# Taylor attention stage: scores computed once and kept in fp32, orders of three engines shifted by a round

**Profiler page.** The page is one execution under the profiler, slowest core; times in us unless marked ns, Lnnn a source line. Parts: engine busy times, 40 slices in busy tenths (PEclk is TensorE's granted clock), DMA queues, the critical chain, the costliest instruction groups (busy, mean ns, idle before and its releaser), DMA issues.

```text
span 697.7 us, 7494 instructions
## 1 busy us (share of the span) xinstructions
PE 597.7 (86%) x3125; PEld 205.7 (29%) x3167; DVE 377.1 (54%) x529; ACT 247.7 (36%) x261; POOL 29.1 (4%) x27
## 2 busy tenths in 40 slices
PE   5445989898999898998978998895876999999997
PEld 4201213242222342212332222252222233433332
DVE  2876756446756355756356755347986666400001
ACT  1663554424554414554415554412002554200000
POOL 1300000200000100000000000110000000000000
PEclk9656999999999998999979999997998999999999
DMA  9880000000000000000000000000000000000000
GB/s 364 349 340 0 1 1 0 1 1 1 0 1 1 0 1 1 1 0 1 1 1 0 1 0 1 1 1 0 0 1 0 1 0 1 1 0 1 1 0 31
DMA packets 3041, 19.33 MB, mean 28 GB/s; under 512 B 320, under 2 KB 320, under 8 KB 960
## 3 DMA queue, kind: packets, MB, share of 16 engines
q1 hardware_dynamic: 2864, 17.83, 6.5%
q10 hardware_dynamic: 144, 1.03, 0.4%
HBM read 18.33 MB, written 0.52 MB: 27 GB/s over the span
## 4 chain that ended last, share of the span: by engine, by line
PE 68%; DVE 19%; ACT 6%; issue 4%; DMA 2%; POOL 1%; POOLq 0%; DVEq 0%; ACTq 0%
PE PROD L604 14%; PE PROD L823 8%; PE X L823 8%; PE S L616 8%; PE X L596 7%; DVE X L1019 5%; DVE aB L1243 4%; PE X L784 3%; ACT big L356 3%; PE X L787 3%; PE X L495 2%; PE M L582 2%; DMA big<-in_adjT 1%; DVE big L1006 1%; DVE nadj L1127 1%
## 5 line engine op out<-in xcount | busy, mean ns | idle before, releaser
L1019 DVE SCALAR_TENSOR_TENSOR X<-wB,v,aB 128x1024 f32<-128x1024 f32 x128 | 161.5, 1289 | 71.5 <-ACT big L356 70.1
L356 ACT ACTIVATE big<-X,v 128x1024 f32<-128x1024 f32 x128 | 137.4, 1112 | 155.0 <-PE X L596 154.5
L604 PE MATMUL PROD<-big,Wh 128*64 128x512 f32 x512 | 130.9, 631 | 3.6 <-ACT big L356 3.3
L596 PE MATMUL X<-nadj,bigI 128*128 128x512 bf16 x234 | 68.6, 391 | 27.6 <-DVE X L1019 24.7
L616 PE MATMUL S<-big,onesf 128*32 128x512 f32 x512 | 68.2, 605 | 5.3 <-ACT big L356 5.3
L604 PEld LDWEIGHTS PROD<-big,Wh 128*64 128x64 f32 x512 | 31.1, 139 | 84.9 <-ACT big L356 45.7
L784 PE MATMUL X<-nadj,bigI 128*128 128x512 bf16 x120 | 39.7, 409 | 13.3 <-DVE aB L1243 8.7
L596 PEld LDWEIGHTS X<-nadj,bigI 128*128 128x128 bf16 x256 | 16.4, 98 | 102.8 <-DVE X L1019 65.0
L1243 DVE TENSOR_TENSOR aB<-aB,X 128x1024 f32<-128x1024 f32 x32 | 39.1, 1221 | 4.7 <-PE X L787 3.8
L787 PE MATMUL X<-wB 96*128 96x512 bf16 (+1 forms) x128 | 41.0, 403 | 0.0
L295 POOL TENSOR_TENSOR rr<-var,mhalf 128x8 f32<-128x8 f32 x8 | 16.9, 2115 | 377.1 <-DVE var L920 377.1
(11 more groups left out here) (246 smaller groups left out, 531.5 us busy)
## 6 DMA issues: line engine op xcount, KB each, us to landing
big<-in_adjT SPq DMA_DIRECT2D x13, 1024.0 KB, 8.0
aB<-in_adjT SPq DMA_DIRECT2D x3, 1024.0 KB, 8.8
cst<-in_cst ACTq DMA_DIRECT2D x1, 1008.5 KB, 5.6
x<-in_xT SPq DMA_DIRECT2D x1, 512.0 KB, 6.3
out<-x SPq DMA_DIRECT2D x2, 256.0 KB, 2.0
```

What stands on the lines that cost most here:

```text
L356: act.activation(prob[:, t % U, :], X[t % 2][:], ACT.Exp, bias=v2[l % 2][:, k:k + 1]).then_inc(p_ready, 1)
L596: last = pe.matmul(X[t % 2][:, hh * BANK:(hh + 1) * BANK], bigI[:], nadj[:, k, half_cols(c, hh)], start=False, stop=True, skip_group_check ...
L604: last = pe.matmul(PROD[c][feat(hh), :], Wh[l % 2][:, k, :], prob[:, t % U, hh * BANK:(hh + 1) * BANK], start=k == 0, stop=k == NB - 1)
L1019: dve.scalar_tensor_tensor(X[t % 2][:], wB[:, cols(c)], v8[l % 2][:, k:k + 1], aB[:, cols(c)], ALU.max, ALU.add).then_inc(x_written, 1)
```

**Old kernel.**

| what | value |
|---|---|
| median of 3 runs | 701.68 us (700.54 to 702.5) |
| the profiled execution's own time | 699.7 us |
| its span | 697.7 us |
| TensorE (PE) busy | 597.7 us, 86% |
| VectorE (DVE) busy | 377.1 us, 54% |
| ScalarE (ACT) busy | 247.7 us, 36% |
| mean granted clock | 0.933 |
| first maximum of the Taylor stage starts | 482.10 us |
| first matmul of the powers (L823, into X) starts | 606.06 us |

**Computes.**

```python
h = h - h.mean(axis=-1, keepdims=True)
h = h / jnp.maximum(jnp.linalg.norm(h, axis=-1, keepdims=True), EPS)
k = h @ w_k
q = h @ w_q
scores = k @ q.T / jnp.sqrt(jnp.float32(EMB))
a_att = jax.nn.softmax(scores, axis=-1)
a = adj.astype(jnp.float32) * a_att
a = a / a.sum(axis=-1, keepdims=True)
result = a
fact = 1.0
for i in range(2, K_TAYLOR):      # K_TAYLOR = 4
    a = a @ a
    fact = fact * i
    result = result + a / fact
return result @ h
```

**Modification.** Each score tile is made once. ScalarE copies it from PSUM to `att` in fp32 (`stored`), and VectorE takes the running maximum from that copy. The negated maximum is spread over all partitions by eight fp32 matmuls (`lower_rows`) and copied to the place of the running maximum (`lower_row`); VectorE adds it to each stored tile in place (`lowered`), and ScalarE takes the exponential in place. The row totals come from TensorE (`absorb`: four matmuls with a column of ones, one per strip of 32 output partitions, per pair of tiles), in place of VectorE's running sum. The scores of the second half are made and stored while the first half is lowered and absorbed, each step in a later round than the one before it, with LAG = 5. The two memsets ahead of the stage go.

```diff
-        m3 = sb("m3", [P, CB, PARTS], bf16)
+        sT = sq[:, 1, :]
...
+        TURN = [(PROD[0], PROD[1]), (M, PROD[1])]
+        LOWER = [(M, S), (M, PROD[1])]
+        LAG = 5
+        back = [X[0][:, BANK:CH], M[:]]
...
-            def max_row(c):
-                act.wait_ge(mrow_psum, c + 1)
-                act.activation(KQ[KPAD:KPAD + PARTS, c, 0, :], (M, S)[c][:].bitcast(bf16)[0:PARTS, :],
-                               ACT.Copy).then_inc(mrow_ready, 1)
+            def stored(c, k):
+                s = NB * c + k
+                act.wait_ge(s_ready, s + 1)
+                act.activation(att[c][:, k, :], X[s % 2][:], ACT.Copy).then_inc(s_stored, 1)
+
+            def lower_row(c):
+
+                act.wait_ge(low_psum, c + 1)
+                for b in range(2):
+                    act.activation(accf[:, half_cols(c, b)], LOWER[c][b][:], ACT.Copy).then_inc(low_ready, 1)
 
             def attention(c, k):
-                s = NB * c + k
-                act.wait_ge(s_ready, NCH * NB + s + 1)
-                act.activation(att[c][:, k, :], X[k % 2][:], ACT.Exp).then_inc(a_ready, 1)
+                act.wait_ge(s_lowered, NB * c + k + 1)
+                act.activation(att[c][:, k, :], att[c][:, k, :], ACT.Exp).then_inc(a_ready, 1)
+
+            def totals_copy(c):
+                act.wait_ge(a_summed, c + 1)
+                if c:
+                    act.wait_ge(rowsum_psum, c)
+                act.activation(sT, S[:], ACT.Copy).then_inc(rowsum_ready, 1)
 
             def reciprocal_copy(c):
                 act.wait_ge(rowrec_psum, c + 1)
...
                 act.wait_ge(zT_psum, n + 1)
                 q, c = n // NCH, n % NCH
                 new = Y[q % 2][:, CB * c:CB * (c + 1), :].rearrange("p (h b) f -> p b h f", h=2)
-                act.activation(new, (S, M)[n % 2][:].rearrange("p (b h f) -> p b h f", b=HB, h=2),
+                act.activation(new, back[n % 2].rearrange("p (b h f) -> p b h f", b=HB, h=2),
                                ACT.Copy).then_inc(y_ready, 1)
 
-            max_row(0)
-            max_row(1)
             for k in range(NB):
+                stored(0, k)
+            for k in range(NB):
+                stored(1, k)
+                if k == LAG - 2:
+                    lower_row(0)
+                if k >= LAG:
+                    attention(0, k - LAG)
+            for k in range(NB - LAG, NB):
                 attention(0, k)
+                if k == NB - 3:
+                    lower_row(1)
             for k in range(NB):
                 attention(1, k)
-                if k == 7:
+                if k == 2:
+                    totals_copy(0)
+                if k == 6:
                     reciprocal_copy(0)
-                if k == 11:
+                if k == 10:
                     turned(0)
+            totals_copy(1)
             reciprocal_copy(1)
             for n in range(1, 3 * NCH):
                 turned(n)
...
-            def score(s, c, jb, depth):
+            def score(s):
+                c, jb = s // NB, s % NB
+                if s >= 2:
+                    pe.wait_ge(s_stored, s - 1)
                 for hh in range(2):
                     pe.matmul(X[s % 2][:, hh * BANK:(hh + 1) * BANK], bigI[:], nadj[:, jb, half_cols(c, hh)],
                               start=True, stop=False)
                 for hh in range(2):
                     last = pe.matmul(X[s % 2][:, hh * BANK:(hh + 1) * BANK],
-                                     KQ[0:depth, jb // CB, 1, (jb % CB) * P:(jb % CB + 1) * P],
-                                     KQ[0:depth, c, 0, hh * BANK:(hh + 1) * BANK], start=False, stop=True)
+                                     KQ[0:KPAD, jb // CB, 1, (jb % CB) * P:(jb % CB + 1) * P],
+                                     KQ[0:KPAD, c, 0, hh * BANK:(hh + 1) * BANK], start=False, stop=True)
                 last.then_inc(s_ready, 1)
 
             def max_columns(c):
 
                 pe.wait_ge(max_done, NB * (c + 1))
                 for b in range(CB):
-                    last = pe.transpose(PROD[b // HB][:, (b % HB) * P:(b % HB + 1) * P],
+                    last = pe.transpose(TURN[c][b // HB][:, (b % HB) * P:(b % HB + 1) * P],
                                         accf[:, c * CH + b * P:c * CH + (b + 1) * P], ident)
                 last.then_inc(maxT_psum, 1)
 
-            def max_rows(c):
-                pe.wait_ge(m3_ready, c + 1)
+            def lower_rows(c):
+
+                pe.wait_ge(vm_ready, c + 1)
                 for b in range(CB):
-                    last = pe.transpose((M, S)[c][:].bitcast(bf16)[0:PARTS, b * P:(b + 1) * P], m3[:, b, :], identb[:])
-                last.then_inc(mrow_psum, 1)
-
-            pe.wait_ge(kT_ready, 2 * NCH)
-            pe.wait_ge(y0_ready, NCH)
-            for s in range(NCH * NB):
-                if s >= 2:
-                    pe.wait_ge(max_done, s - 1)
-                score(s, s // NB, s % NB, KPAD)
-                if s == NB + 2:
-                    max_columns(0)
-                if s == NB + 8:
-                    max_rows(0)
-            max_columns(1)
-            max_rows(1)
-            pe.wait_ge(mrow_ready, NCH)
+                    last = pe.matmul(LOWER[c][b // HB][:, (b % HB) * P:(b % HB + 1) * P], vm[:, b:b + 1].broadcast_to([P, P]),
+                                     ident, start=True, stop=True)
+                last.then_inc(low_psum, 1)
 
             def propagate(out, c, src, jb):
 
...
                                      start=jb == 0, stop=jb == NB - 1)
                 return last
 
+            def absorb(c, k):
+                pe.wait_ge(a_ready, NB * c + k + 1)
+                last = propagate(PROD[c], c, Y[1], k)
+                if k == NB - 1:
+                    last.then_inc(q_psum, 1)
+                if k % 2 == 0:
+                    return
+                if c and k == 1:
+                    pe.wait_ge(rowsum_ready, c)
+                for strip in range(4):
+                    tile, hh = k - 1 + strip // 2, strip % 2
+                    last = pe.matmul(S[32 * strip:32 * strip + 32, :], onesf[:, 0:32],
+                                     att[c][:, tile, hh * BANK:(hh + 1) * BANK], start=k == 1, stop=k == NB - 1)
+                if k == NB - 1:
+                    last.then_inc(a_summed, 1)
+
             def row_totals(c):
                 pe.wait_ge(rowsum_ready, c + 1)
-                for b in range(CB):
-                    last = pe.matmul((M, X[0])[c][:, b:b + 1], rowsum[:, c, b * P:(b + 1) * P], onesf[:, 0:1],
+                for bb in range(HB):
+                    last = pe.matmul((M, X[0])[c][:, 2 * bb:2 * bb + 2], sT[:, bb * P:(bb + 1) * P], pick,
                                      start=True, stop=True)
                 last.then_inc(rowsum_psum, 1)
 
...
 
                 pe.wait_ge(rowrec_ready, c + 1)
                 for b in range(CB):
-                    hh, bb = b // HB, b % HB
+                    hh, bb = b % 2, b // 2
                     col = rec8[:, b:b + 1].broadcast_to([P, F])
                     last = pe.matmul((M, X[0])[c][feat(hh), bb * P:(bb + 1) * P], col, ident, start=True, stop=True)
                 last.then_inc(rowrec_psum, 1)
...
                 if n > 1:
                     pe.wait_ge(y_ready, n - 1)
                 for bb in range(HB):
-                    last = pe.transpose((S, M)[n % 2][:, bb * P:(bb + 1) * P], z[n % 2][:, bb * P:(bb + 1) * P], ident)
+                    last = pe.transpose(back[n % 2][:, bb * P:(bb + 1) * P], z[n % 2][:, bb * P:(bb + 1) * P], ident)
                 last.then_inc(zT_psum, 1)
 
-            for s in range(2):
-                score(NCH * NB + s, 0, s, KPAD + PARTS)
-            for c in range(NCH):
-                for k in range(NB):
-                    s = NB * c + k
-                    pe.wait_ge(a_ready, s + 1)
-                    last = propagate(PROD[c], c, Y[1], k)
-                    if k == NB - 1:
-                        last.then_inc(q_psum, 1)
-                    if s + 2 < NCH * NB:
-                        score(NCH * NB + s + 2, (s + 2) // NB, (s + 2) % NB, KPAD + PARTS)
-                    if c and k == 2:
-                        row_totals(0)
-                    if c and k == 5:
-                        spread_totals(0)
-                    if c and k == 9:
-                        turn(0)
+            pe.wait_ge(kT_ready, 2 * NCH)
+            pe.wait_ge(y0_ready, NCH)
+            for s in range(NB + 1):
+                score(s)
+            for k in range(NB):
+                if k < NB - 1:
+                    score(NB + k + 1)
+                if k == 0:
+                    max_columns(0)
+                if k == 2:
+                    lower_rows(0)
+                if k > LAG:
+                    absorb(0, k - LAG - 1)
+            absorb(0, NB - LAG - 1)
+            max_columns(1)
+            for k in range(NB - LAG, NB):
+                absorb(0, k)
```

(84 more changed lines are left out.)

**Estimate beforehand.** VectorE bounds the first 16 rounds (to 504), VectorE and TensorE nearly level the middle (541), then the exchange (553), TensorE the last 16 (581, against 602); with about 1 us at the tail, some 22 us less: 680 us, range 672 to 689.

**Outcome.** Faster: a run takes 3.3% less time than it did.

The kernel after takes 678.95 us (median of 4 runs, 676.46 to 680.15), the kernel before in the same comparison 702.09 us (700.54 to 703.3): a ratio of 0.967, interval 0.963 to 0.970, or 23.1 us less. The profiled execution of the kernel after has a span of 676.5 us, 21.2 less than before.

What follows compares the result with a forecast made beforehand.

Steps and rivals of the forecast that it cites:

- the last rounds: Last 16 rounds, second half: TensorE at 1.01 + 0.53 us each, plus 3 for the first half's totals, to about 581.
- The move of the totals: Row totals go from VectorE to TensorE, at 1.07 us per pair of blocks, 0.53 per block.
- The middle rounds: 12 rounds while both halves are worked on: about 2.5 us each, VectorE and TensorE nearly level, to about 541.
- the addition: VectorE's added pass over each stored tile, in lowering it by the maximum: 32 of about 1.22 us.
- The order of the engines' lists: Rival: the five-round lag fails, steps follow each other inside each round (4.5, later 3.8 us), about 745 us; slower 0.03.
- the first half's totals: Extra TensorE work during the last 16 rounds: 3 us.
- a fall of the clock: Smaller doubt: the clock may drop while TensorE waits for the maxima, as around 530 before; could cost some us.
- The total: Whole kernel: some 22 us fall away, the rest of the kernel stays, 680 us expected.
- the exchange between them: Exchange of the second half's maxima, after the middle rounds: about 12 us, mostly filled with five remaining absorptions, to about 553.
- a tail: End of the stage: last VectorE sum goes, totals' products halve, a PSUM copy is new; about 1 us saved.

**Why the prediction was right, and where it missed.**

The kernel went from 702.09 to 678.95 us, where 680 was predicted. The main cause: TensorE makes 32 score tiles fewer, in rounds that TensorE bounds. Putting 32 sets of four score-shaped matmuls back beside the propagations, in the order where the two halves do not overlap, lengthened the stage (from the first score to the copy of the last spread reciprocals) by 30.1 us, 0.94 us each, of the some 33 us that they cost TensorE: nearly all of the removed work was on the path. Only part of it is gained, because the row totals came onto the same engine: a tile in the last rounds costs 1.43 us (1.87 + 1.00 per pair) where it cost 1.98, which is 0.55 less 32 times, 17.6 us if nothing else stood in between.

**Where the 21.7 us of the stage lie.** With scores made once and totals on TensorE, but with the two halves one after the other, the stage was 108.2 us against 126.7 before and 105.0 after. So 18.5 us come without any overlap of the halves and 3.2 with it; each of the two orders lost a little to a lower clock behind a wait, 1.8 and about 1.6 us, which cancels between them. The 18.5 are, read from the two chains and not shown by runs of their own: the second pass 65.1 us (536.86 to about 602) against 55.7 (530.46 to 586.15), 9.4 less, and not 17.6, because besides the tiles it holds 3.3 us of waits, 1.8 us of lower clock and 4.6 us of work with maxima, totals and the first turn, where the kernel before had 1.7 us besides its tiles; from the last maximum to the first propagation 9.3 against 2.4 us, 6.9 less, since a lowering by VectorE can begin with the first half while the second half's maximum is still exchanged; tail and head about 2.

**The move of the totals** was predicted to cost 0.53 us per tile on TensorE, from the same form in the earlier layers, and it costs 0.50. It is a condition of the gain in this order: with the totals left on VectorE the kernel took 707.36 us against 699.67 of the kernel before (one run), since VectorE then makes three passes of 1.22 us a round, 3.65 us.

**The middle rounds** were predicted at 2.5 us with VectorE and TensorE nearly level, and are 2.40: the chain goes over VectorE (busy for 28.5 of 29 us), and TensorE has no idle time for most of them either. The term that was off is the addition, taken as 1.22 us: nothing waits for its end on VectorE, and the next maximum starts 1.14 us after its start. The Trainium skill, page "VectorE: DVE Perf Modes", section "The TRN2 errata — SBUF-src ops pay a fixed extra latency per instruction", gives the time of an fp32 `tensor_tensor` addition of N elements as (N + 151)/0.96 ns, which makes an estimate of 1.224 us for 1024. The trace agrees for the duration of one (1.22 to 1.23 us), and this case's chain shows a maximum that starts 1.14 us behind the start of the addition in front of it.

**The order of the engines' lists** was the way in which the prediction could have come out slower: store, maximum, addition, exponential and propagation in one chain in every round, 745 us. It did not happen. How near it was: with exponential and absorption moved into the round of the lowering, and one score still ahead, the stage grew by only 1.6 us (3.3 in the middle, less 1.6 by which the clock did better in the last rounds); with the score moved into its own round too the kernel took 725.36 us, 3.4% above the kernel before. The price of that second step was mis-sized too, 4.5 us per round expected and 5.45 measured: with 2 us of waiting in each round the granted clock averaged 0.70, and in half of the rounds the same four matmuls took 1.98 in place of 1.08 us. So the shift creates no gain of its own, and it guards the gain: a score ahead is what it needs.

**The last rounds** were the step that missed. The prediction added up TensorE's work alone, 1.54 us per tile and 3 us for the first half's totals, 27.7 us. The work is less (1.43 per tile, since two propagations in a row take 1.87 us and not twice 1.01, and 2.65 for the totals, 25.5 us), but the rounds took 30.6 us, because TensorE stood still three times, before 560.25, 566.60 and 573.82, and because its clock fell behind the first of these waits (a mean of 0.64 for 4.7 us), which cost about 1.6 us. The prediction had named a fall of the clock as a doubt, but behind the wait for the maxima, where it stayed at 1.00 (540 to 551 us). Where the same rounds with the same waits ran at full clock, in the orders with the two halves one after the other and with exponential and absorption in the round of the lowering, they took 29.0 us. VectorE waited 5.0 us for the totals in front of its reciprocals, with eleven lowerings left to run behind them; ScalarE waited in the same way for the spread reciprocals and for the turned features. With these steps moved later in the two lists the last rounds took 25.4 us, the stage 5.4 us less, and the kernel 674.49 us (ratio to before 0.962, against 0.967, which is 3.4 us). The Trainium skill, page "TensorE: Matmul & The Clock Gate", section "Architectural detail: the array is 16× 32×32, not 1× 128×128", says that ScalarE and VectorE take their instructions strictly in order. The trace agrees: no lowering passed the waiting reciprocals from 552.8 to 557.8 us.

**The total**, 22 us predicted and 23.1 measured between the medians, is thus partly a matter of terms that cancel: about 1 us too much for the middle rounds, 2 too much for TensorE's work in the last rounds, about 1 too much for the exchange between them (12 against 11.3), a tail that shrank by 1.7 us (5.2 to 3.5) where 1 was expected, and nothing for the waits and the lower clock behind one of them, which are 5 us together. That the time came out within 1.1 us of the forecast is in part luck.

**What to carry to other kernels.**

When work is computed twice to save a store, count what the store needs on each engine: here it cost ScalarE 32 copies and VectorE 32 additions, and in this order it paid only because VectorE's other sum could move to TensorE. Where engines run lists in order, keep one piece of the bounding engine's own work ahead of every wait, and put a wait for a slow round trip (totals, reciprocals, spread) so late in each list that its answer is there; look in the chain for places where it leaves the bounding engine.

**What the runs showed of the hardware that was not expected.**

- A VectorE pass over 128 x 1024 fp32 took 1.221 us with one operand in PSUM and 1.225 us with both in SBUF. Two such additions in a row, with no wait between them, took 2.36 us and five took 5.77 us, so each one behind the first costs about 1.14.
- TensorE's clock fell with short idle times that repeat: a ring with about 2 us of waiting in each round of 5.45 us ran at an average granted clock of 0.70, and four fp32 matmuls took 1.98 us in place of 1.08 in half of its rounds. One wait of TensorE for the last maxima and the first exponential, ahead of the second pass, cost 1.8 us in the same way (eight propagation matmuls in 3.68 us instead of 1.87). Such a fall does not come each time: the three waits of the last rounds, with 0.6 to 1.5 us of idle time each, were followed by one of about 1.6 us in the kernel after (30.6 us for the rounds), and by none where the same rounds stood behind another middle part (29.0 us in three kernels, at a granted clock of 1.00).
- Eight fp32 matmuls of two propagations in a row took 1.87 us; with four other matmuls between the two they took 1.01 us each, 2.02 in all.
- Sums over partitions in four strips of 32 outputs, in fp32, cost 1.00 us for two tiles of 128 x 1024, against 1.87 us for the propagation of the same two tiles.
